# A graph kernel in float32: product groups merged two by two, and the diagonal back blocks packed into full tiles

## What was changed

Groups of the same stage are merged two by two as long as they have at most two back tiles together: 32 groups a batch become 16, and 18 in the last step. In the diagonal stages the six partly filled back tiles (one, two and three blocks for each of two units) become three tiles of four blocks. Products within a merged group are ordered so that neighbours go to different halves of the columns. Positions counted in groups or tiles, and the constants of the order's model, are set anew.

```diff
+def stage_groups(stage):
+    if any(I == J for natural_units, _ in stage for I, J in natural_units):
+        (units, _), = stage
+        return [([(I, I, 0) for I, _ in units], [[(I, I, 1, 1), (I, I, 3, 3)] for I, _ in units]),
+                ([(I, I, k) for k in range(1, KB) for I, _ in units], [[(I, I, 2, 2) for I, _ in units]])]
+    out = []
+    for k in range(KB):
+        for natural_units, back_units in stage:
+            out.append(([(I, J, k) for I, J in natural_units], [[(I, J, k, KB)] for I, J in back_units]))
+    merged = []
+    while out:
+        natural, back = out.pop(0)
+        if out and len(back) + len(out[0][1]) <= BACK_BANKS:
+            more_natural, more_back = out.pop(0)
+            natural, back = natural + more_natural, back + more_back
+        merged.append((natural, back))
+    return merged
...
-        for k in range(KB):
-            for natural_units, back_units in stage:
-                back = []
-                for I, J in back_units:
-                    blocks = k if I == J else KB
-                    if blocks:
-                        back.append((I, J, k, blocks, n))
-                        n += 1
-                out.append(([(I, J, k) for I, J in natural_units], back))
+        for natural, back in stage_groups(stage):
+            tiles = []
+            for pieces in back:
+                at, placed = 0, []
+                for I, J, k, blocks in pieces:
+                    placed.append((I, J, k, blocks, at))
+                    at += P * blocks
+                tiles.append((n, placed))
+                n += 1
+            out.append((natural, tiles))
...
-Y_TURN_AT, SUM_AT, TURN_SUMS_AT = (0, 1), 28, 29
-END_TURN_LAG = 2
+Y_TURN_AT, SUM_AT, TURN_SUMS_AT = (0, 0), 13, 14
+END_TURN_LAG = 1
...
-COPY_Y_AT, ROOT_AT, STORE_AT, COPY_SUMS_AT = 0, 16, 32, 34
+COPY_Y_AT, ROOT_AT, STORE_AT, COPY_SUMS_AT = 0, 13, 26, 28
...
-TURN_US, PRODUCT_US = 0.109, 0.454
+TURN_US, PRODUCT_US, SWITCH_US = 0.109, 0.427, 0.31
...
-AHEAD = 2
+AHEAD = 3
...
-            now += PRODUCT_US * columns / SB + sum(TURN_US * b[3] for b in back_products)
-            if g in Y_TURN_AT:
-                now += KB * TURN_US
+            now += SWITCH_US + PRODUCT_US * columns / SB + TURN_US * blocks
+            now += Y_TURN_AT.count(g) * KB * TURN_US
...
-            def turn_back(p, parity, I, J, k, blocks, n):
+            def turn_back(p, parity, n, placed):
                 if due(count := p * NB + n + 1 - BACK_BANKS):
                     pe.wait_ge(back_ready, count)
-                for i in range(blocks):
-                    at = S_AT[parity, I, J, i] + P * (k - first_block(I, J, i))
-                    last = pe.transpose(turned[:, n % BACK_BANKS, P * i:P * i + P], s_store[:, at:at + P], ident[:, :])
+                for I, J, k, blocks, into in placed:
+                    for i in range(blocks):
+                        at = S_AT[parity, I, J, i] + P * (k - first_block(I, J, i))
+                        last = pe.transpose(turned[:, n % BACK_BANKS, into + P * i:into + P * i + P],
+                                            s_store[:, at:at + P], ident[:, :])
                 last.then_inc(s_turned, 1)
...
             def group_products(p, parity, g, groups):
-                natural, back_products = groups[g]
...
+                natural, tiles = groups[g]
+                ends, pieces = ends_of_sums(groups), pieces_of(tiles)
+                if len({lane(J).start for _, J, _ in natural}) == 1:
+                    for (I, J, k), (n, piece, ends_tile) in zip(natural, pieces, strict=True):
+                        natural_product(parity, ends, I, J, k)
+                        back_product(p, parity, ends, n, piece, ends_tile)
+                    return
                 for I, J, k in natural:
...
+                    natural_product(parity, ends, I, J, k)
+                if len(tiles) == 2 and len(pieces) == 4:
+                    pieces = [pieces[i] for i in (0, 2, 1, 3)]
+                for n, piece, ends_tile in pieces:
+                    back_product(p, parity, ends, n, piece, ends_tile)
```

More of the change, by code:

```diff
@@ L181, with back_slot, pieces_of @@
 END_GROUPS, end_count, _, _ = groups(END_STAGES)
-END_HALF_GROUP = KB * END_FIRST_HALF - 1
+END_HALF_GROUP = len(groups(END_STAGES[:END_FIRST_HALF])[0]) - 1
 END_HALF_DONE = groups(END_STAGES[:END_FIRST_HALF])[1]
 assert end_count == NB
-assert NB % BACK_BANKS == 0 and NB % BACK_SLOTS == 0
+assert NB % BACK_BANKS == 0
+def back_slot(parity, n):
+    return (n + NB * parity) % BACK_SLOTS
+assert 2 * NB % BACK_SLOTS == 0
+def pieces_of(tiles):
+    return [(n, piece, piece is placed[-1]) for n, placed in tiles for piece in placed]
 def ends_of_sums(groups):
     first, last = {}, {}
[L192 to L196, removed]
+    for g, (natural, tiles) in enumerate(groups):
+        products = [("natural", J, (I, J, k)) for I, J, k in natural]
+        products += [("back", I, (I, J, k)) for _, (I, J, k, _, _), _ in pieces_of(tiles)]
+        for kind, target, chunk in products:
+            first.setdefault(target, (kind, *chunk))
+            last[target] = (kind, *chunk)
     return first, last
 def first_odd(groups):
[L202 to L205, removed]
+    with_x = [g for g, (natural, tiles) in enumerate(groups)
+              if any(I % 2 for I, _, _ in natural) or any(piece[1] % 2 for _, piece, _ in pieces_of(tiles))]
+    into_y = [g for g, (natural, tiles) in enumerate(groups)
+              if any(J % 2 for _, J, _ in natural) or any(piece[0] % 2 for _, piece, _ in pieces_of(tiles))]
     return with_x[0], into_y[0]
@@ L212 @@
 RESIDUAL_AT, CENTRE_AT, NORMALISE_AT = 2, 9, 18
-Y_TURN_AT, SUM_AT, TURN_SUMS_AT = (0, 1), 28, 29
-END_TURN_LAG = 2
+Y_TURN_AT, SUM_AT, TURN_SUMS_AT = (0, 0), 13, 14
+END_TURN_LAG = 1
 FIRST_TURNS_AT = 0
-COPY_Y_AT, ROOT_AT, STORE_AT, COPY_SUMS_AT = 0, 16, 32, 34
-END_STORE_AT = 18
-END_COPY_AT, END_SQUARE_AT, END_ROOT_AT, END_HALF_STORE_AT = (END_HALF_DONE + i for i in (1, 5, 7, 9))
+COPY_Y_AT, ROOT_AT, STORE_AT, COPY_SUMS_AT = 0, 13, 26, 28
+END_STORE_AT = 14
+END_COPY_AT, END_SQUARE_AT, END_ROOT_AT, END_HALF_STORE_AT = (END_HALF_DONE + i for i in (1, 4, 6, 8))
 X_LOAD_AT = LOAD_OF[0, 0]
 CHUNK_US, COLUMN_US = 0.14, 2.08e-3
-TURN_US, PRODUCT_US = 0.109, 0.454
+TURN_US, PRODUCT_US, SWITCH_US = 0.109, 0.427, 0.31
 X_US, Y_US, TWO_CHUNKS_US = 0.6, 1.3, 2.0
 LAG_US = 1.1
-AHEAD = 2
+AHEAD = 3
 def tensor_order(mirrors, products):
@@ L265, in tensor_order @@
             order.append(("group", g))
-            natural, back_products = groups[g]
-            columns = sum(SB - P * first_block(*n) for n in natural) + sum(P * b[3] for b in back_products)
-            now += PRODUCT_US * columns / SB + sum(TURN_US * b[3] for b in back_products)
-            if g in Y_TURN_AT:
-                now += KB * TURN_US
+            natural, tiles = groups[g]
+            blocks = sum(piece[3] for _, piece, _ in pieces_of(tiles))
+            columns = sum(SB - P * first_block(*n) for n in natural) + P * blocks
+            now += SWITCH_US + PRODUCT_US * columns / SB + TURN_US * blocks
+            now += Y_TURN_AT.count(g) * KB * TURN_US
             done_at[g] = now
@@ L822, in root_degrees, with copy_back @@
                 act.activation(d[:, :], deg_inv[:, :], ACT.Sqrt).then_inc(d_ready, 1)
-            def copy_back(p, n, blocks):
+            def copy_back(p, parity, n, placed):
                 act.wait_ge(s_turned, p * NB + n + 1)
@@ L828, in copy_back @@
                     act.wait_ge(back_used, count)
-                act.activation(back[:, n % BACK_SLOTS, 0:P * blocks], turned[:, n % BACK_BANKS, 0:P * blocks],
+                width = sum(P * piece[3] for piece in placed)
+                act.activation(back[:, back_slot(parity, n), 0:width], turned[:, n % BACK_BANKS, 0:width],
                                ACT.Copy).then_inc(back_ready, 1)
@@ L867, in step @@
                     copy_y(q, 0, NB)
-                for _, back_products in GROUPS if has(b, 0) else END_GROUPS:
-                    for _, _, _, blocks, n in back_products:
+                for _, tiles in GROUPS if has(b, 0) else END_GROUPS:
+                    for n, placed in tiles:
                         if n == COPY_SUMS_AT and has(b, 0):
@@ L872, in step @@
                         if has(b, 1):
-                            copy_back(p, n, blocks)
+                            copy_back(p, 1 - parity, n, placed)
                         if n == COPY_Y_AT and has(b, 2):
@@ L987, in turn_back @@
                 last.then_inc(s_turned, 1)
             def group_turns(p, parity, g, groups):
-                for I, J, k, blocks, n in groups[g][1]:
-                    turn_back(p, parity, I, J, k, blocks, n)
-            def group_products(p, parity, g, groups):
-                natural, back_products = groups[g]
-                first, last = ends_of_sums(groups)
-                for I, J, k in natural:
[L997 to L1006, removed]
```

(30 more changed lines are left out.)

## What the kernel has to compute

```
Ws  = 0.5 * (W + W.T)
A   = sigmoid(U @ U.T)              # once, U is 2048 x 16
K   = Ws * A
d   = rsqrt(max(K.sum(-1), 1e-12))
g   = w_scale * ((K * d[:, None] * d[None, :]) @ x)
out = layernorm(x + g)              # over the 64 features
```

## Where the time went without the edit

| what | before |
|---|---|
| times, three runs | 645.53, 652.63 and 1374.63 us; median 652.63 us |
| profiled execution, span | 643.2 us, 11,900 instructions |
| TensorE matmuls, busy | 608.6 us, 95% |
| VectorE, busy | 420.1 us, 65% |
| GpSimd, busy | 330.0 us, 51% |
| ScalarE, busy | 188.9 us, 29% |
| DMA | 143.54 MB, mean 223 GB/s; slices of the span between 151 and 306 GB/s until the last batch |
| copies `back<-turned` | x288, 144.4 us, mean 525 ns |
| back transposes `turned<-s_store` | x960 |
| products `y<-s_store`, `y<-back` | x640 and x576 |
| first y transposes of two batches one after the other | at 300.86 and 370.37 us, 69.5 us apart |

### One profiled run, no edit

How to read it: one execution, slowest core, us unless ns; L and a number is a source line. 1 busy time by engine, 2 the same in 40 slices (tenths; PEclk the granted TensorE clock), 3 DMA queues, 4 the chain that set the end, 5 groups by cost and what they waited for, 6 DMA issues and landing times.

```text
span 643.2 us, 11900 instructions
## 1 busy us (share of the span) xinstructions
PE 608.6 (95%) x3558; PEld 340.1 (53%) x3558; DVE 420.1 (65%) x1135; ACT 188.9 (29%) x379; POOL 330.0 (51%) x296
## 2 busy tenths in 40 slices
PE   5799989999999999997999999998999998999994
PEld 4344355655556555654556555655556554655441
DVE  4766577675877487765977487755877486763122
ACT  4423232223222322223222322222222322224432
POOL 0654236462784368551794368651884368552200
PEclk9955699999999999999999999999999999999998
DMA  8879569865898679965898579875798579810100
GB/s 269 259 270 306 171 228 301 306 215 187 260 292 287 195 218 288 303 221 159 259 306 297 179 237 287 290 226 169 253 301 281 186 232 300 266 43 11 34 18 16
DMA packets 87565, 143.54 MB, mean 223 GB/s; under 512 B 5584, under 2 KB 21968, under 8 KB 87504
## 3 DMA queue, kind: packets, MB, share of 16 engines
q1 hardware_dynamic: 78992, 138.56, 67.1%
q10 hardware_dynamic: 8512, 4.20, 2.2%
HBM read 138.54 MB, written 4.19 MB: 222 GB/s over the span
## 4 chain that ended last, share of the span: by engine, by line
PE 86%; DMA 9%; DVE 2%; issue 2%; SPq 1%; ACT 0%; DVEq 0%
PE y L999 28%; PE mirror L944 25%; PE turned L986 16%; PE y L1004 8%; DMA w_ring<-in_adj_dram 8%; PE mirror L978 1%; PE mirror L955 1%; PE y L921 1%; PE y L919 1%; PE turned L921 1%; PE mirror L968 1%; PE turned L919 1%; DVE s_store L652 1%; DMA res<-in_L_gnn_U_dram 1%; SPq L507 1%
## 5 line engine op out<-in xcount | busy, mean ns | idle before, releaser
L583 POOL TENSOR_TENSOR colacc<-colacc,s_store 128x512 f32<-128x512 f32 (+3 forms) x221 | 235.9, 1068 | 117.4 <-DVE s_store L652 105.7
L829 ACT ACTIVATE back<-turned 128x512 f32<-128x512 f32 (+3 forms) x288 | 144.4, 525 | 374.3 <-PE turned L986 373.5
L633 DVE TENSOR_TENSOR mirror<-mirror,w_ring 128x512 f32<-128x512 f32 (+1 forms) x288 | 183.0, 638 | 92.1 <-PE mirror L944 79.5
L944 PEld LDWEIGHTS mirror<-ident,w_ring 128*128 128x128 f32 x1088 | 151.5, 208 | 144.3 <-issue 78.3
L999 PE MATMUL y<-s_store,x_scaled 128*64 128x512 f32 (+3 forms) x640 | 219.1, 553 | 0.0
L944 PE MATMUL mirror<-ident,w_ring 128*128 128x128 f32 x1088 | 197.7, 314 | 17.5 <-DMA w_ring<-in_adj_dram 8.9
L1004 PE MATMUL y<-back,x_scaled 128*64 128x512 f32 (+3 forms) x576 | 199.3, 535 | 0.0
L652 DVE SCALAR_TENSOR_TENSOR s_store<-mirror,a_store 128x512 f32<-128x512 f32 (+1 forms) x320 | 192.2, 602 | 2.5 <-PE y L1004 1.8
L986 PE MATMUL turned<-ident,s_store 128*128 128x128 f32 x960 | 141.2, 275 | 0.2
L986 PEld LDWEIGHTS turned<-ident,s_store 128*128 128x128 f32 x960 | 110.8, 143 | 34.4 <-ACT back L829 18.8
L574 POOL TENSOR_TENSOR colacc<-s_store 128x512 f32<-128x512 f32 (+1 forms) x32 | 36.5, 1142 | 120.5 <-DVE s_store L652 120.5
(11 more groups left out here) (71 smaller groups left out, 208.9 us busy)
## 6 DMA issues: line engine op xcount, KB each, us to landing
w_ring<-in_adj_dram SPq DMA_DIRECT2D x256, 512.0 KB, 6.8
x_in<-in_x_dram SPq DMA_DIRECT2D x8, 512.0 KB, 4.6
out_dram<-res ACTq DMA_DIRECT2D x7, 512.0 KB, 7.9
out_dram<-w_ring ACTq DMA_DIRECT2D x4, 128.0 KB, 1.9
res<-in_L_gnn_U_dram SPq DMA_DIRECT2D x1, 128.0 KB, 3.5
w_col<-in_L_gnn_w_scale_dram ACTq DMA_DIRECT2D x1, 0.5 KB, 2.6
```

The source lines that it names most:

```text
L583: pool.tensor_tensor(acc, acc, chunk, ALU.add).then_inc(cols_added, 1)
L633: last = dve.tensor_tensor(bank, bank, w_pairs(m, k, first, KB), ALU.add)
L829: act.activation(back[:, n % BACK_SLOTS, 0:P * blocks], turned[:, n % BACK_BANKS, 0:P * blocks], ACT.Copy).then_inc(back_ready, 1)
L944: last = pe.transpose(mirror[:, mirror_bank(c), P * j - col0:P * j - col0 + P], w_pairs(m, j, k, k + 1), ident[:, :])
```

## Timing with the edit

New time over old: 1.030, so slower.

The changed kernel takes 662.85 us (659.22 to 663.46, four runs) against 651.92 us of the kernel before. The ratio is 1.030, with a 95% interval of 1.021 to 1.039: it is slower. The profiled execution took 663.26 us, of which the span is 661.5 us.

The account below looks back on a forecast made before the run. The prediction took TensorE to bound the seven steps with both work streams. From about 648 us, some 32 us saved (29 in seven batches, 3.5 in the last) less 5 us of new waits gave 621 us, range 606 to 640 us.

Parts of the forecast that it names:

- the pacer: In the seven steps with both work streams, TensorE sets the pace; the chain that ended last is 86% TensorE.
- The saving of a merger: On TensorE, merging two small groups saves 0.25 to 0.35 us; about 14 mergers count, roughly 4.2 us a batch.
- waits given back: In the merged order, waits for w_ring and for VectorE's s_store may grow, taken as 5 us.
- its way to the other side: Not faster if each of seven batches gained 4 us waiting for adjacency loads or a mirror bank: near 646 us.
- A second term: TensorE's saving from fewer alternations between products and transposes: 29 us in seven batches, 3.5 us in the last, some 32 us.
- the waits from coarser groups: Coarser groups free single-buffered units and ask for mirror chunks in larger lumps; part of the 5 us for waits.

## Afterwards

### Why the prediction was wrong

**The main cause.** The change sets the order model's constants anew (lookahead 3 instead of 2 among them), and with half as many groups it has half as many places. Transposes of mirror chunks thereby come too early and in lumps. With these places alone put into the kernel before, nothing merged and nothing packed, the time rose from 657.16 to 684.87 us, a ratio of 1.045 (1.036 to 1.053). The whole change came out at 1.030 (1.021 to 1.039), so merging and packing gave back part of that, 1.4% by the two ratios, whose intervals overlap.

**Too early, more than too lumpy.** The kernel before with only the new constants, its chunks on average one small group (one chunk's products) earlier and still spread out, took 675.66 against 651.05 us at like clock. With chunks behind every second group but not early on average (0.1 group later), it took 662.05 us. The changed kernel with only the lookahead back at 2 took 658.28 us at clock 0.936, against 663.26 us of the changed kernel and 661.23 us of the kernel before, both at 0.937. So the lookahead alone takes back 5 us. It cut TensorE's waits for loads from 18.4 to 5.7 us, but brought the column sums close behind the last chunks: their wait for GpSimd rose from 2.8 to 16.5 us, and another 15.2 us went on mirror banks. TensorE was thus still idle 41 us in the seven steady steps (those with both work streams), where the kernel before was 15 us.

**How an early chunk costs time.** TensorE takes its work in the order written. An early chunk meets a load still in flight (TensorE's waits for `w_ring` rose from 8.9 to 18.4 us) or a mirror bank that VectorE has not emptied (2.5 to 17.7 us). VectorE, also in order, meets a unit of `s_store` whose products stand behind the waiting transposes (its waits for products rose from 1.8 to 20.9 us, and to 40.7 us with the new constants on the old groups). The Trainium skill, "PSUM — Partial Sum Buffer", section "Engine vs sequencer instructions", says that matmuls start and complete in program order. The trace agrees: in the 2.86 us for which one chunk waited for its load, no matmul ran.

**What bounds the kernel: right, but incomplete.** The prediction took TensorE as the pacer, and it was, at 487.56 of 502.42 us. It read TensorE's slices as 97 to 100% busy; 97% is their mean, and single fortieths of the span in these steps were at 80 and 82%. And it did not ask what kept TensorE at 97%: an order in which few transposes came before their data was ready (9 waits for loads, 8.9 us, and 2 for mirror banks, 2.5 us). That fit was part of what the change replaced.

**The saving of a merger: there, but smaller than forecast.** The prediction had a merger of two small groups save 0.25 to 0.35 us, and 32 us in all. In the trace a merged group with four mirror transposes takes 3.42 us, where two small groups with four mirror transposes took 3.66 us: 0.24 us saved. Over the seven steady steps two pairs of profiles have their chunks at equal places, small groups against merged and packed ones. At the early places of the change the stretch is 542.19 against 517.73 us, 24.5 us less. At the later places of lookahead 2 it is 515.41 against 512.57 us, only 2.8 us less: TensorE works 14.8 us less there, and the 16.5 us for the column sums take most of it back. Two whole runs at the later places at like clock (0.963 and 0.964) took 657.04 and 647.25 us, 9.8 us apart. So a saving is seen each time, but between 3 and 25 us, where the forecast had 29 us of its 32 us in these seven steps.

**The step that failed: waits given back, taken as 5 us.** The prediction took 32 us of saving less 5 us of new waits for loads and for VectorE. TensorE's idle time grew by 28.5 us in the seven steady steps of the profile, 4.1 us each. The prediction had named this as its way to the other side, with 4 us a step, and had priced that case near 646 us because it kept the whole saving of 32 us beside it (648 - 32 + 28 is 644 us). A second term was mis-sized too: TensorE's busy time fell by only 13.2 us between the two profiles, of which the changed kernel's also holds stretches at half clock. And the prediction took the waits from coarser groups alone. It had no term for the new constants of the order's model, which by themselves cost 3.8% in the kernel before. I had these constants and the order's function in front of me, and did not lay out by hand where the chunks would go. The new order transposes the first two chunks of unit (1, 3) ahead of the products of that unit's last two chunks of the batch before, which release it; the old order put one of them between these products and one behind.

**The clock took a further share.** Between column sums the kernel before ran at a granted 1.00 throughout; the changed kernel fell to the lower level, 1.2 GHz, in five stretches, each near waits. The same work (eight mirror and eight back transposes, two pairs of products) from the changed kernel's timeline, at the lower clock and at the higher one:

```profile
93.47 1.98 PE L975 MATMUL mirror<-ident,w_ring 128*128 128x128 f32 x8 [1.39 <-DVE s_store L682]
95.25 1.89 PE L1018 MATMUL turned<-ident,s_store 128*128 128x128 f32 x8
97.06 0.64 PE L1030 MATMUL y<-s_store,x_scaled 128*64 128x512 f32 x1
...
98.93 0.74 PE L975 MATMUL mirror<-ident,w_ring 128*128 128x128 f32 x4
```

```profile
390.16 1.35 PE L975 MATMUL mirror<-ident,w_ring 128*128 128x128 f32 x8 [1.39 <-DVE s_store L682]
391.35 1.04 PE L1018 MATMUL turned<-ident,s_store 128*128 128x128 f32 x8
392.31 0.64 PE L1030 MATMUL y<-s_store,x_scaled 128*64 128x512 f32 x1
...
394.18 1.70 PE L975 MATMUL mirror<-ident,w_ring 128*128 128x128 f32 x12
```

5.46 us against 4.02 us: 1.4 us more for one dip, after 1.45 and 1.39 us of idleness close together. Five dips of this size would be some 7 us, an estimate from this pair.

**Left open.** That merged groups with well-placed chunks beat the kernel before was not shown: the nearest run, with lookahead 2, is level with it within 1%, and one of its waits, 16.5 us for GpSimd's column sums, stands where the sums come just behind the last chunks; no run moved the sums. Being early was separated from lumps on the small groups alone, and how the loss from it splits between loads, banks and the clock was not separated.

### What to carry to other kernels

Where an in-order engine interleaves two streams, a change of granularity or of the order's model can change every wait: lay out the old and the new order side by side, and for each moved piece ask whether its load, its bank and its consumer's target are free by then. Joining like work does save switches (0.24 us a merger here), but it removes places where the other stream could go in. To price such a change, put the new order into the old kernel alone; here that one run showed a cost of 27.7 us with none of the savings.

### What the runs showed of the hardware

In the first step, which has no products yet, TensorE ran at 1.2 GHz for over 40 us although it was busy without a gap. The window view of the kernel before, 36 to 76 us (us, busy of each engine, granted clock, DMA share, GB/s):

```profile
36.00:76.00 40.00, 40.00 (x130) 18.98 (x132) 25.95 (x80) 11.78 (x24) 19.39 (x22) 0.50 0.73 240
```

In this profile it fell after a wait of 2.53 us for a load that ended at 32.02 us; in the changed kernel's profile it was already at this level at 20 us, which is where the 3.5 us of the first step come from:

```profile
20.00:76.00 56.00, 55.58 (x174) 26.46 (x173) 35.54 (x102) 17.14 (x33) 26.94 (x27) 0.50 0.79 253
```

It rose again at about 77 us before and 80 us after, once the column-sum matmuls had begun (75.43 and 78.91 us).

One run of the kernel before with a mean clock of 0.992 took 629.46 us, another at 0.944 651.05 us. Worked out from these means and the spans (627.7 and 649.2 us), about 10 us of the faster run and 73 us of the other were at the lower level, an estimate. So the faster run cannot have spent in its first step the 44 us at the lower level that the profile shows; no profile of such a run was taken. The Trainium skill, "TensorE: Matmul & The Clock Gate", section "Part 1: The HAM clock gate", has the throttled state as the default and says that "activity releases the throttle". The two levels agree with the trace. But 40.00 us busy of 40.00 us, nearly half of it mirror transposes, did not release it in this stretch. If the estimate holds, most of the 3% between two runs of one kernel can be the clock of its first step.
